# A two-layer graph network: the last five tiles of each layer are projected straight from the sums, under a stricter order check

## The chip, the cores and the metric

The kernel runs on one core of a Trainium2 chip. The metric is the device time of one execution in microseconds (us). The engines of the core are TensorE (PE, with its weight loads shown apart as PEld), VectorE (DVE), ScalarE (ACT), GpSimd (POOL) and SyncE (SP); each runs its own instruction queue in order, and they meet through semaphores.

## The reference

There are 6250 nodes with 512 features and 106,250 edges, sorted by their destination node (every node has a loop to itself). Each of two layers normalises the nodes, multiplies them with a 512x512 weight, and sums the weighted rows of the source nodes at the destination:

```python
h = jnp.maximum(_layernorm(x, axis=-1), 0.0)
x = x + _L0_gnn_ref(h, L0_gnn_weight, edge_weight, src, dst)
h = jnp.maximum(_layernorm(x, axis=-1), 0.0)
x = x + _L1_gnn_ref(h, L1_gnn_W, L1_gnn_b, edge_weight, src, dst)
return x
...
support = x @ W
msgs = support[edge_src] * edge_weight[:, None]
agg = jax.ops.segment_sum(msgs, edge_dst, num_segments=x.shape[0])
gc_out = agg + b
return jax.nn.relu(gc_out) + x      # layer 0 returns agg alone
```

The kernel sums first and multiplies with the weight afterwards, which is the same by linearity.

## The kernel before

**Units.** The edges are cut into 832 chunks of 128. Four chunks are a group (208 groups in a layer, numbered 0 to 207), four groups a block (52 blocks). The nodes are 49 tiles of 128 rows, numbered 0 to 48; tile 48 has 106 rows. Since the edges are sorted and a node has 17 edges on average, a group of 512 edges spans some 30 nodes, and its sums fit in a window of 42 columns.

**What happens to a group.** POOL issues four indirect DMAs (L453), each of which gathers the 128 source rows of a chunk from `h_dram` (a row is stored as two f16 halves) into one of 16 row buffers. Before the four it waits until the sums of the group four back are done (L449), which frees the buffers. DVE writes the four 0/weight matrices of the group three ahead (`make_hot`, L951). On PE, `add_up` (L714) does 8 matmuls of 512 columns for the group; ACT copies their result out of PSUM (L605, "evacuation" below); `fold_up` (L725) turns it with 4 small f32 matmuls, 8 records in the trace; DVE adds the result into the sums `aggT` (`add_in`, L970). `fold_up` of a group waits for its evacuation and for the `add_in` of the group before.

**What happens to a tile.** Once all groups that reach a tile are added, the tile's 512 sums are multiplied with the layer's weight (`product`, L689: 4 f32 matmuls of 512 columns, 8 records). In `project` the sums come from a staged copy that ACT makes (L568) and PE waits for that copy. The tile then ends on DVE and ACT. In layer 0 these are: step 1 (DVE L904, L906, L909: residual and moments), the root of the variance on ACT (L578), step 2 (DVE L912, L914), two normalised copies on ACT (L587, L588), step 3 (DVE L919, L922), and the stores to `h_dram` and `y_dram` by SP. In layer 1 they are step 1 (L929, the bias) and step 2 (L935, relu and residual), then the store of the output.

**The order of the work.** It is written out by hand, in pairs of blocks: three pairs without tiles, the pairs in which block number `bl` carries tile `bl` - 6, and a last pair (blocks 50 and 51, `last=True`) that carries tiles 44 to 46. Tiles 47 and 48 come after all groups (L750). The row buffers for tiles (`xt`, `pair`) are 3: two in turn and one for tile 48. Layer 1 gathers what layer 0 stored, so POOL begins it only when the last store of layer 0 has landed (L434).

**The order check.** The kernel reads the node of the first edge of each group (its base) and compares it with a table `low` (L368, L848). If one base is under its bound, or the edges are not sorted, a flag sends all engines into a general path (the `Else` branches), which handles one chunk after the other. The check is what permits a tile to be projected at its place.

## Time and profile before

| quantity | value |
| --- | --- |
| median of 3 runs | 2225.63 us (2223.25 to 2228.8) |
| profiled execution, its own time | 2222.4 us |
| its span in the trace | 2220.8 us |
| mean granted TensorE clock | 0.892 of full speed |
| PE busy | 1734.7 us, 78% |
| POOL busy | 1631.7 us, 73% |
| DVE busy | 868.1 us, 39% |
| ACT busy | 474.5 us, 21% |
| DMA | 239 GB/s on average over 2220.8 us |

The span is what the trace covers; the profiled execution took 1.6 us more than its span. Shares of busy time are averages over the whole span; what bounds a stretch is read from the waits in it.

### The profile page before, as it was taken

The numbers are of one execution on the slowest core, as the hardware profiler recorded it, in microseconds if no ns is written. First come the engines' busy times: TensorE is split into PE (matmuls) and PEld (weight loads), VectorE is DVE, ScalarE is ACT, GpSimd is POOL, SyncE is SP. The second block draws the span as 40 slices with busy tenths as digits, with TensorE's granted clock in tenths as the row PEclk, the third lists the DMA queues.
The fourth block names the chain that finished last, engine by engine and source line by source line (L and its number), as shares of the span: only waits on it lengthen the run. The fifth ranks groups of instructions, "written<-read, shape, count | busy, mean of one in ns | idle before, by whom it ended". The sixth has DMA issues, their size and how long they took to land.

```text
span 2220.8 us, 29685 instructions
## 1 busy us (share of the span) xinstructions
PE 1734.7 (78%) x7465; PEld 910.1 (41%) x7465; DVE 868.1 (39%) x2859; ACT 474.5 (21%) x810; POOL 1631.7 (73%) x1727
## 2 busy tenths in 40 slices
PE   1177888788888788788877788888878788888888
PEld 0033444444444434444434344444444444444444
DVE  8622344444444444443442233333333233333333
ACT  7411222222222222222221111111111111111111
POOL 6677777777777777777737777777777777777774
PEclk9988798989889998989887889989899989889898
DMA  8877788888888788878857777777777777777775
GB/s 312 292 211 209 239 253 248 250 244 253 252 253 244 246 252 252 248 243 253 252 171 216 210 229 238 230 237 239 238 236 231 238 239 236 232 237 238 238 237 169
DMA packets 179266, 529.83 MB, mean 239 GB/s; under 512 B 31498, under 2 KB 33988, under 8 KB 179242
## 3 DMA queue, kind: packets, MB, share of 16 engines
q0 software_dynamic: 133120, 436.31, 66.1%
q1 hardware_dynamic: 46122, 93.25, 11.6%
q8 instruction: 8, 0.13, 0.0%
q14 instruction: 16, 0.13, 0.0%
HBM read 478.24 MB, written 51.20 MB: 238 GB/s over the span
## 4 chain that ended last, share of the span: by engine, by line
PE 29%; POOL 26%; issue 20%; DMA 16%; DVE 5%; DVEq 1%; ACT 1%; SPq 1%; POOLq 0%; ACTq 0%
POOL rows L453 26%; DMA rows<-h_dram,idx_now 16%; PE ps L714 14%; PE ps L725 7%; PE ps L689 7%; DVE scratch L951 1%; DVE aggT L970 1%; DMA scratch<-in_x_dram 1%; DVE stats L800 1%; DVE scratch L818 1%; DVEq L951 0%; DVE stats L906 0%; DVE scratch L904 0%; ACT wmat L506 0%; DMA h_dram<-scratch 0%
## 5 line engine op out<-in xcount | busy, mean ns | idle before, releaser
L453 POOL DMA_INDIRECT rows<-h_dram,idx_now x1664 | 1572.7, 945 | 537.5 <-issue 503.4
L714 PE MATMUL ps<-rows,scratch 128*128 128x512 f16 x3328 | 993.4, 432 | 299.2 <-DMA rows<-h_dram,idx_now 292.5
L714 PEld LDWEIGHTS ps<-rows,scratch 128*128 128x128 bf16 x3328 | 317.8, 111 | 861.1 <-DMA rows<-h_dram,idx_now 522.4
L951 DVE SCALAR_TENSOR_TENSOR scratch<-ps,relT,w 128x126 bf16<-128x126 f32 x1676 | 465.7, 339 | 458.8 <-PE ps L714 407.5
L725 PEld LDWEIGHTS ps<-fold,scratch 128*128 128x128 f32 x3328 | 479.6, 212 | 231.2 <-ACT scratch L605 125.4
L725 PE MATMUL ps<-fold,scratch 128*128 128x42 f32 x3328 | 465.1, 294 | 128.9 <-DVE aggT L970 124.6
L605 ACT ACTIVATE scratch<-ps 128x512 f32<-128x512 f32 x416 | 247.4, 595 | 1406.3 <-PE ps L714 1406.3
L689 PE MATMUL ps<-wmat,scratch 128*128 128x512 f32 x752 | 368.4, 635 | 0.0
L970 DVE TENSOR_TENSOR aggT<-aggT,ps 128x168 f32 x416 | 133.8, 322 | 212.4 <-PE ps L725 211.8
L689 PEld LDWEIGHTS ps<-wmat,scratch 128*128 128x128 f32 x752 | 144.9, 203 | 148.5 <-issue 148.5
L904 DVE TENSOR_TENSOR scratch<-scratch,ps 128x512 f32<-128x512 f32 x49 | 33.7, 687 | 332.1 <-PE ps L689 332.1
L929 DVE TENSOR_TENSOR ps<-ps,scratch 128x512 f32<-128x512 f32 x49 | 34.3, 699 | 313.5 <-PE ps L689 313.5
L578 ACT ACTIVATE std<-mv,eps 128x1 f32<-128x1 f32 x49 | 14.4, 294 | 277.7 <-DVE mv L909 277.7
L568 ACT ACTIVATE scratch<-aggT 128x512 f32 (+1 forms) x94 | 58.7, 625 | 1.4 <-DVE aggT L970 1.4
L375 POOL TENSOR_TENSOR scratch<-wmat,scratch 128x512 f16<-128x512 f32 x24 | 27.7, 1155 | 28.1 <-DVE scratch L824 28.1
L587 ACT ACTIVATE ps<-scratch,shift,rstd 128x512 f32<-128x512 f32 x49 | 38.3, 782 | 24.3 <-DVE shift L914 24.3
L506 ACT ACTIVATE wmat<-scratch,shift,rstd 128x512 f32<-128x512 f32 x49 | 39.4, 804 | 12.0 <-DVE shift L812 12.0
L588 ACT ACTIVATE scratch<-scratch,shift,rstd 128x512 f16<-128x512 f32 x49 | 39.1, 798 | 0.0
L919 DVE TENSOR_TENSOR scratch<-ps,scratch 128x512 f16<-128x512 f32 x49 | 33.8, 691 | 6.1 <-ACT scratch L588 2.1
L906 DVE BATCH_NORM_STATS2 stats<-scratch 128x6 f32<-128x512 f32 x49 | 34.0, 695 | 1.7
L935 DVE SCALAR_TENSOR_TENSOR scratch<-ps,scratch 128x512 f32<-128x512 f32 x49 | 33.4, 681 | 0.1
L922 DVE SCALAR_TENSOR_TENSOR scratch<-ps,scratch 128x512 f32<-128x512 f32 x49 | 33.3, 680 | 0.0
(68 smaller groups left out, 264.0 us busy)
## 6 DMA issues: line engine op xcount, KB each, us to landing
rows<-h_dram,idx_now POOLq DMA_INDIRECT x1664, 3.8
scratch<-in_x_dram SPq DMA_DIRECT2D x24, 512.0 KB, 4.9
h_dram<-scratch SPq DMA_DIRECT2D x24, 512.0 KB, 3.6
scratch<-in_x_dram SPq DMA_DIRECT2D x48, 256.0 KB, 4.4
h_dram<-scratch SPq DMA_DIRECT2D x48, 256.0 KB, 3.9
y_dram<-scratch SPq DMA_DIRECT2D x48, 256.0 KB, 4.2
scratch<-y_dram SPq DMA_DIRECT2D x48, 256.0 KB, 6.2
out_dram<-scratch SPq DMA_DIRECT2D x48, 256.0 KB, 3.5
```

The lines of the kernel that those rows point to most:

```text
L453: pool.indirect_dma_start(out=rows[:, k, :], out_offset=None, in_=h_dram[l][:, :], in_offset=bass.IndirectOffsetOnAxis(ap=idx_now[:, m, k: ...
L506: ins = act.activation(o, ln_x[:, b, i, :], ACT.Relu, bias=shift[:, b, i:i + 1], scale=rstd[:, b, i:i + 1])
L568: act.activation(stage[:, b], aggT[:, :, bass.ds(t * P, P)], ACT.Copy).then_inc(s_stage, 1)
L587: act.activation(ht[:, par, :], xt[:, b, :], ACT.Relu, bias=shift[:, b, 0:1], scale=rstd[:, b, 0:1])
L588: act.activation(pair[:, b, 0:D], xt[:, b, :], ACT.Relu, bias=shift[:, b, 0:1], scale=rstd[:, b, 0:1]).then_inc(s_h, 1)
L605: act.activation(agg[:, q % 2, :], ps[:, q % 2, :], ACT.Copy).then_inc(s_evac, 1)
L689: last = nc.tensor.matmul(ps[:, 6 + b, :], sums(k), wmat[:, l, k, :], start=(k == 0), stop=(k == KD - 1))
L714: last = nc.tensor.matmul(ps[:, q % 2, :], hot3[:, q, c, :], rows[:, q * GC + c, part_ * D:(part_ + 1) * D], start=(c == 0 and part_ == 0) ...
L725: last = nc.tensor.matmul(ps[:, 4, k * WIN:(k + 1) * WIN], agg[:, q % 2, k * P:(k + 1) * P], fold[:, :], start=True, stop=True)
L929: nc.vector.tensor_tensor(ps[:, 6 + b, :], ps[:, 6 + b, :], bias_t, ALU.add).then_inc(s_x1, 1)
L951: last = nc.vector.scalar_tensor_tensor(out=hot3[:, q, k, 0:3 * WIN].rearrange("p (a j) -> p a j", a=3), in0=places, scalar=relT[:, bass.d ...
L970: nc.vector.tensor_tensor(cols, cols, ps[:, 4, 0:KD * WIN].rearrange("p (k j) -> p k j", k=KD), ALU.add).then_inc(s_add, 1)
```

## The change

Five things are changed.

1. The table `low` is stricter at its end: the bases of groups 203 and 204 must be at or above node 6016 (the first of tile 47), those of groups 205 to 207 at or above node 6144 (the first of tile 48). POOL writes the two bounds with two memsets after the table is made.
2. On PE, tiles 44 to 47 are projected straight from `aggT` in the last pair of blocks, each after a wait for the additions it needs; only tile 48 is left behind the last addition. The ACT copies of tiles 44 to 46 are gone.
3. In block 51 PE folds group 206 before it adds up group 207; before, group 207 was added up first.
4. DVE and ACT do the steps of tiles 46 and 47 earlier, some of them ahead of the last two groups.
5. A fourth buffer for tile rows holds tile 47, loaded at the start of the layer behind tile 48's.

```diff
-        xt = part(3 * D).rearrange("p (b d) -> p b d", b=3)
+        xt = part(4 * D).rearrange("p (b d) -> p b d", b=4)
...
                 load(l, TILES - 1, 2)
+                load(l, TILES - 2, 3)
...
+            pool.wait_ge(s_const, 10)
+            nc.gpsimd.memset(low[:, GROUPS - 5:GROUPS - 3], float((TILES - 2) * P)).then_inc(s_const, 1)
+            nc.gpsimd.memset(low[:, GROUPS - 3:GROUPS], float((TILES - 1) * P)).then_inc(s_const, 1)
...
-                            if take and not (last and m):
+                            if take and not last:
                                 stage_tile(n, m, t, START + l * GROUPS + GB * (bl - 1))
...
-                                if last and (m, q) in ((0, 2), (1, 0)):
-
-                                    stage_tile(n + 1, 1 - m, t + 1, START + l * GROUPS + GB * bl)
+                                if last and m and l == 0 and q == 2:
+
+                                    std_tile(n + 1, 0)
+                                    relu_tile(n + 1, 0, 16 * (PAIRS - 1))
+                                    std_tile(n + 2, 3)
...
+                    def project_at_once(t, groups):
+
+                        pe.wait_ge(s_add, START + l * GROUPS + groups)
+                        bank_free(l, t)
+                        product(l, t % 2, lambda k: aggT[:, k, t * P:(t + 1) * P])
...
-                                add_up(bl, q)
-                                if q or m:
-                                    fold_up(bl if q else bl - 1, (q - 1) % GB)
-                                if take and q == 1 and not (last and m):
+                                if last and m and q == GB - 1:
+                                    fold_up(bl, q - 1)
+                                    add_up(bl, q)
+                                else:
+                                    add_up(bl, q)
+                                    if q or m:
+                                        fold_up(bl if q else bl - 1, (q - 1) % GB)
+                                if take and not last and q == 1:
                                     project(l, l * TILES + bl - LAG, m)
-                                if last and (m, q) in ((0, 3), (1, 1)):
-
-                                    project(l, l * TILES + bl - LAG + 1, 1 - m)
+                                if last and (m, q) == (0, 1):
+                                    project_at_once(TILES - 5, GROUPS - 8)
+                                if last and (m, q) == (0, 2):
+                                    project_at_once(TILES - 4, GROUPS - 8)
+                                if last and (m, q) == (1, 0):
+                                    project_at_once(TILES - 3, GROUPS - 5)
+                                if last and (m, q) == (1, 1):
+                                    project_at_once(TILES - 2, GROUPS - 3)
...
-                    for t in (TILES - 2, TILES - 1):
-                        pe.wait_ge(s_add, START + (l + 1) * GROUPS)
-                        bank_free(l, t)
-                        product(l, t % 2, lambda k: aggT[:, k, t * P:(t + 1) * P])
+                    project_at_once(TILES - 1, GROUPS)
...
                             for q in range(GB):
-                                make_hot(l, bl * GB + q + AHEAD, (q + AHEAD) % GB)
+                                final = last and m and q == GB - 1
+                                if not final:
+                                    make_hot(l, bl * GB + q + AHEAD, (q + AHEAD) % GB)
...
-                                    ending(*((TILES - 4, q + 1) if q < 3 else (TILES - 3, 1)))
+                                    if q == 2:
+                                        ending(TILES - 3, 1)
+                                    if q < 3:
+                                        ending(TILES - 4, q + 1)
+                                    else:
+                                        ending(TILES - 3, 2)
...
+                                if final:
+                                    make_hot(l, bl * GB + q + AHEAD, (q + AHEAD) % GB)
                         add_in(2 * i + 1, GB - 2, base[2 * GB - 2])
                         if last:
-                            ending(TILES - 3, 2)
+                            ending(TILES - 2, 1)
+                            ending(TILES - 3, 3)
+                            ending(TILES - 2, 2)
                         add_in(2 * i + 1, GB - 1, base[2 * GB - 1])
...
-                    ending(TILES - 3, 3)
-                    ending(TILES - 2, 1)
-                    ending(TILES - 2, 2)
+                    ending(TILES - 2, 3)
                     ending(TILES - 1, 1)
                     ending(TILES - 1, 2)
-                    ending(TILES - 2, 3)
                     ending(TILES - 1, 3)
```

**PE, end of layer 0** (layer 1 has the same order). The rows run from `add_up` of group 203 to the last product before; a product is the 128x512 matmuls x4 with `wmat`, `add_up` the ones with `rows`, `fold_up` the ones with `fold`. Before:

```order
L714 MATMUL ps<-rows,scratch 128x512 x8
L725 MATMUL ps<-fold,scratch 128x42 x4
L689 MATMUL ps<-wmat,scratch 128x512 x4
L714 MATMUL ps<-rows,scratch 128x512 x8
L725 MATMUL ps<-fold,scratch 128x42 x4
L714 MATMUL ps<-rows,scratch 128x512 x8
L725 MATMUL ps<-fold,scratch 128x42 x4
L689 MATMUL ps<-wmat,scratch 128x512 x4
L714 MATMUL ps<-rows,scratch 128x512 x8
L725 MATMUL ps<-fold,scratch 128x42 x4
L714 MATMUL ps<-rows,scratch 128x512 x8
L725 MATMUL ps<-fold,scratch 128x42 x8
```

These are `add_up` 203, `fold_up` 202, tile 45, 204, fold 203, 205, fold 204, tile 46, 206, fold 205, 207, folds 206 and 207; then the products of tiles 47 and 48 follow in one row of x8. In the changed kernel, from `fold_up` of group 202 on:

```order
L739 MATMUL ps<-fold,scratch 128x42 x4
L728 MATMUL ps<-rows,scratch 128x512 x8
L739 MATMUL ps<-fold,scratch 128x42 x4
L703 MATMUL ps<-wmat,aggT 128x512 x4
L728 MATMUL ps<-rows,scratch 128x512 x8
L739 MATMUL ps<-fold,scratch 128x42 x4
L703 MATMUL ps<-wmat,aggT 128x512 x4
L728 MATMUL ps<-rows,scratch 128x512 x8
L739 MATMUL ps<-fold,scratch 128x42 x8
L728 MATMUL ps<-rows,scratch 128x512 x8
L739 MATMUL ps<-fold,scratch 128x42 x4
L703 MATMUL ps<-wmat,aggT 128x512 x4
```

These are fold 202, 204, fold 203, tile 46, 205, fold 204, tile 47, 206, folds 205 and 206, 207, fold 207, tile 48. Tile 45 stands ahead of `add_up` of group 203. The number of matmuls is the same.

**ACT, end of layer 0.** The rows run from the evacuation (L605, later L619) of group 206 to that of group 207 and what stands beside it; `std` is the root of the variance. Before, the two evacuations stand together:

```order
L605 ACTIVATE scratch<-ps 128x512 x2
L578 ACTIVATE std<-mv,eps 128x1
L587 ACTIVATE ps<-scratch,shift,rstd 128x512
L588 ACTIVATE scratch<-scratch,shift,rstd 128x512
L578 ACTIVATE std<-mv,eps 128x1
```

In the changed kernel:

```order
L619 ACTIVATE scratch<-ps 128x512
L592 ACTIVATE std<-mv,eps 128x1
L601 ACTIVATE ps<-scratch,shift,rstd 128x512
L602 ACTIVATE scratch<-scratch,shift,rstd 128x512
L592 ACTIVATE std<-mv,eps 128x1
L619 ACTIVATE scratch<-ps 128x512
```

The evacuation of group 207 now stands behind the root, the two copies of tile 46 and the root of tile 47.

**DVE, end of layer 0.** The rows run from `add_in` of group 205 to `add_in` of group 207 (L970, later L996). Before:

```order
L970 TENSOR_TENSOR aggT<-aggT,ps 128x4x42
L904 TENSOR_TENSOR scratch<-scratch,ps 128x512
L906 BN_STATS stats<-scratch 128x6
L909 BN_AGGR mv<-stats 128x2
L970 ISA
L970 TENSOR_TENSOR aggT<-aggT,ps 128x4x42
L912 RECIPROCAL rstd<-std 128x1
L914 SCALAR_TENSOR_TENSOR shift<-mv,rstd 128x1
L970 ISA
L970 TENSOR_TENSOR aggT<-aggT,ps 128x4x42
```

In the changed kernel, from `make_hot` (L977) of the group three ahead of 207 on:

```order
L977 SCALAR_TENSOR_TENSOR scratch<-ps,relT,w3 128x126 x4
L996 ISA
L996 TENSOR_TENSOR aggT<-aggT,ps 128x4x42
L930 TENSOR_TENSOR scratch<-scratch,ps 128x512
L932 BN_STATS stats<-scratch 128x6
L935 BN_AGGR mv<-stats 128x2
L945 TENSOR_TENSOR scratch<-ps,scratch 128x512
L948 SCALAR_TENSOR_TENSOR scratch<-ps,scratch 128x512
L938 RECIPROCAL rstd<-std 128x1
L940 SCALAR_TENSOR_TENSOR shift<-mv,rstd 128x1
L996 ISA
L996 TENSOR_TENSOR aggT<-aggT,ps 128x4x42
```

Between the additions of groups 206 and 207 now stand step 1 of tile 47, step 3 of tile 46 and step 2 of tile 47; before it was step 2 of tile 46 alone.

## Rows read from the trace of the kernel before

**Rows 1.** Gathers, line L453: duration ns min/median/max, first and last start; landing.
```profile
L453 POOL DMA_INDIRECT rows<-h_dram,idx_now x1664: 942/946/1120, 92.4 to 2197.8; - x185
...
DMA to landing us min/median/max: 3.4/3.8/7.1
```

**Rows 2.** Timeline of POOL between the layers: start us, us, instruction, idle before.
```profile
1127.18 0.95 POOL L453 DMA_INDIRECT rows<-h_dram,idx_now  x1 [0.30 <-issue]
...
1130.94 0.95 POOL L453 DMA_INDIRECT rows<-h_dram,idx_now  x1 [0.30 <-issue]
...
1159.44 0.94 POOL L453 DMA_INDIRECT rows<-h_dram,idx_now  x1 [27.56 <-issue]
```

**Rows 3.** Timeline of PE, end of layer 0.
```profile
1122.78 3.68 PE L689 MATMUL ps<-wmat,scratch 128*128 128x512 f32 x8
1126.30 1.89 PE L714 MATMUL ps<-rows,scratch 128*128 128x512 f16 x8
1128.03 0.98 PE L725 MATMUL ps<-fold,scratch 128*128 128x42 f32 x8
1128.84 1.90 PE L714 MATMUL ps<-rows,scratch 128*128 128x512 f16 x8
...
1140.77 1.06 PE L725 MATMUL ps<-fold,scratch 128*128 128x42 f32 x8 [0.61 <-DVE aggT L970]
1142.35 8.83 PE L689 MATMUL ps<-wmat,aggT 128*128 128x512 f32 x16 [0.52 <-DVE aggT L970]
```

**Rows 4.** Stretches of layer 0's end: us, busy us of PE, PEld, DVE, ACT, POOL; PE clock; DMA share, GB/s.
```profile
1123.00:1140.00 17.00, 17.00 (x80) 9.58 (x79) 9.04 (x27) 4.63 (x9) 6.75 (x8) 1.00 0.68 226
1140.00:1143.00 3.00, 1.87 (x12) 1.42 (x12) 1.42 (x5) 1.68 (x3) 0.00 (x0) 1.00 0.00 0
1143.00:1146.00 3.00, 3.00 (x5) 1.08 (x4) 0.76 (x2) 0.00 (x0) 0.00 (x0) 0.51 0.45 175
```

**Rows 5.** Timeline of DVE, end of layer 0.
```profile
1130.78 1.12 DVE L951 SCALAR_TENSOR_TENSOR scratch<-ps,relT,w 128x126 bf16<-128x126 f32 x4 [0.90 <-PE ps L714]
1131.81 0.32 DVE L970 TENSOR_TENSOR aggT<-aggT,ps 128x168 f32 x1
...
1147.78 0.69 DVE L904 TENSOR_TENSOR scratch<-scratch,ps 128x512 f32<-128x512 f32 x1 [4.02 <-PE ps L689]
...
1149.34 0.18 DVE L909 BATCH_NORM_AGGREGATE mv<-stats 128x2 f32<-128x6 f32 x1
...
1151.21 0.69 DVE L904 TENSOR_TENSOR scratch<-scratch,ps 128x512 f32<-128x512 f32 x1 [0.97 <-PE ps L689]
```

**Rows 6.** Timeline of ACT, end of layer 0.
```profile
1139.38 0.60 ACT L605 ACTIVATE scratch<-ps 128x512 f32<-128x512 f32 x1 [1.95 <-PE ps L714]
1139.87 0.29 ACT L578 ACTIVATE std<-mv,eps 128x1 f32<-128x1 f32 x1
```

**Rows 7.** Timeline of PE, end of layer 1.
```profile
2188.45 1.89 PE L714 MATMUL ps<-rows,scratch 128*128 128x512 f16 x8
...
2202.64 0.60 PE L714 MATMUL ps<-rows,scratch 128*128 128x512 f16 x2 [1.25 <-DMA rows<-h_dram,idx_now]
...
2204.67 1.91 PE L725 MATMUL ps<-fold,scratch 128*128 128x42 f32 x8 [0.61 <-DVE aggT L970]
2207.10 9.26 PE L689 MATMUL ps<-wmat,aggT 128*128 128x512 f32 x16 [0.52 <-DVE aggT L970]
```

**Rows 8.** Timeline of DVE, end of layer 1.
```profile
2212.96 0.70 DVE L929 TENSOR_TENSOR ps<-ps,scratch 128x512 f32<-128x512 f32 x1 [5.92 <-PE ps L689]
...
2216.39 0.70 DVE L929 TENSOR_TENSOR ps<-ps,scratch 128x512 f32<-128x512 f32 x1 [2.01 <-PE ps L689]
```

**Rows 9.** Stretches with a lowered PE clock, columns as in group 4.
```profile
1100.00:1105.00 5.00, 4.38 (x19) 3.77 (x19) 0.66 (x2) 1.11 (x2) 3.78 (x5) 0.50 0.94 302
1105.00:1110.00 5.00, 5.00 (x15) 1.95 (x14) 2.31 (x9) 0.60 (x1) 3.79 (x5) 0.61 0.86 280
```

**Rows 10.** The page's line on all DMA.
```profile
DMA packets 179266, 529.83 MB, mean 239 GB/s; under 512 B 31498, under 2 KB 33988, under 8 KB 179242
```

92 lines of the change are left out of this document (50 added, 42 removed).

## The prediction

> **What bounds the kernel now.** I looked first at the gathers by their line. 1664 of them start between 92.4 and 2197.8 us, each takes POOL 946 ns, and a row lands 3.8 us later in the median [rows 1]. In the timeline of POOL they follow each other with 0.30 us between them, so one every 1.25 us [rows 2]; 832 of them are 1040 us for a layer. The body of a layer therefore goes at POOL's pace, and the change touches no gather. What it can reach are two pieces: the gap between the layers, from POOL's last gather of layer 0 (1130.94) to its first of layer 1 (1159.44), idle 27.56 us [rows 2], and the end behind the last gather of layer 1 (2197.8, rows 1) up to 2220.8, the span.
>
> Next the timeline of PE in these two pieces. Layer 0: PE is busy without a gap from 1123 to 1140 at full clock (17.00 of 17.00 us) [rows 4], though POOL has ended its gathers at 1131.9. So PE has a backlog: its own work sets the end there, not the rows. Then it waits 0.61 us for an addition, folds group 207, waits 0.52 us for the last addition, and does tiles 47 and 48 in 8.83 us [rows 3]. DVE takes up tile 48 at 1151.21 [rows 5]. Everything after that (the steps of tile 48, its store, POOL's restart at 1159.44) is left alone by the change. Layer 1: PE waits only 1.25 us for the last row (start 2202.64), then 0.61 and 0.52 us for additions, and does both tiles in 9.26 us from 2207.10 [rows 7]; DVE takes up tile 48 at 2216.39 [rows 8]. So the two numbers to forecast are where 1151.21 and 2216.39 go to.
>
> **The change, part by part.** The point that decides: no matmul goes away. The product of tile 47 moves from behind the last addition to ahead of groups 206 and 207, but on a PE that has a backlog it then delays these groups by its own length. It is hidden only so far as PE had idle time there.
>
> Slots of PE at full clock, from start to start [rows 3]: a product 3.52 (1122.78 to 1126.30), `add_up` 1.73 (1126.30 to 1128.03), `fold_up` 0.81 (1128.03 to 1128.84). DVE: four `make_hot` instructions 1.1 us, begun 0.2 us after the `add_up` they wait for; `add_in` 0.32; step 1 of a tile in layer 0 1.74 (1147.78 to the end of L909 at 1149.52) [rows 5]; step 2, two tiny instructions, 0.35, and step 3, two passes over 512 columns as L904 is one, 1.35, as estimates. ACT: evacuation 0.60, root 0.29 [rows 6].
>
> *Layer 0.* Tile 45 and group 203 trade places; by 1126.30 the same work is done. From there in the new order: add 204, fold 203, tile 46, add 205, fold 204 end at 1126.30 + 1.73 + 0.81 + 3.52 + 1.73 + 0.81 = 1134.9. Tile 47 has to wait for `add_in` of group 204. That stands on DVE behind `make_hot` (1134.3 to 1135.35) and ends at 1135.7: a new stall of 0.8 us. Tile 47 then ends at 1139.2, add 206 at 1140.95, fold 205 at 1141.75. Fold 206, which before had the `add_up` of 207 ahead of it as cover, waits for `add_in` of 205: 0.55 us, start 1142.3. Add 207 ends at 1144.9. Its evacuation stands on ACT behind the root of tile 47, and that waits for DVE: `add_in` 205 to 1142.2, step 2 of tile 46 to 1142.55, `make_hot` to 1143.65, `add_in` 206 to 1143.95, step 1 of tile 47 to 1145.7. So the root ends at 1146.05, the evacuation at 1146.6, and PE stalls 1.75 us before fold 207 (1146.65 to 1147.5). On DVE step 3 of tile 46 and step 2 of tile 47 end at 1147.35, in time; `add_in` 207 ends at 1147.9. Tile 48 starts at 1147.95 and ends at 1151.45 at full clock. Before: 1151.21. The new stalls are 0.8 + 0.55 + 1.75 + 0.45 = 3.55 us. Before, tile 47 started at 1142.35, and its work ahead of it (one product, four `add_up`, five `fold_up` from 1126.30) would have ended at 1140.8, so there were 1.55: 2.0 us more now. What is gained is clock: before, the two tiles took 1151.21 - 1142.35 = 8.86 us where 2 x 3.52 = 7.04 would be full speed, 1.8 lost, since the clock fell to 0.51 between 1143 and 1146 [rows 4].
>
> That clock is the unknown. If it stays full, layer 0 ends 0.2 us later. If tile 48 meets a fall like that one (1.8 us lost) it ends 2.0 later. If all of tile 48 runs at half clock (3.5 lost), 3.7 later. PE now pauses four times for 0.45 to 1.75 us within 13 us, where before two or three pauses were followed by a fall, so I take the middle: 2.0 later.
>
> *Layer 1.* POOL is closer to the end here, yet PE is again nearly without a gap: at 2188.45 [rows 7] the same work is done in either order. Then add 204, fold 203, tile 46, add 205, fold 204 end at 2188.45 + 8.6 = 2197.05; tile 47 waits for `add_in` 204 until 2197.9 (0.85), ends at 2201.4; add 206 at 2203.15, fold 205 at 2203.95, a wait of 0.55 for `add_in` 205, fold 206 to 2205.3, add 207 to 2207.05. All rows have been there since 2202.64. There is no root on ACT in this layer, so the evacuation ends at 2207.85; DVE has done both steps of tile 47 by 2207.9. Fold 207 to 2208.75, `add_in` to 2209.2, tile 48 from 2209.25 to 2212.75. Before 2216.39: 3.6 us earlier. Most of this is clock again: before, fold 207 took 1.91 instead of 1.06 and tile 47 5.86 (2207.10 to 2212.96) instead of 3.52, 3.2 us together [rows 7, 8]; the rest is the 1.25 us wait for rows, now filled, less the new stalls. If the clock falls once for tile 48, 1.8 earlier; if all of it is at half clock, 0.1 earlier. I take 1.8 earlier.
>
> *The rest.* The two memsets on POOL come in a stretch where it waits for the first tiles: nothing. The ACT copies of tiles 44 to 46 go, but ACT was not waited for there: nothing. Tile 45 ahead of group 203 makes that sum 3.5 us later (1125.5); POOL needs it for the first gather of group 207 at 1127.18 [rows 2], so 1.7 us are left, and even a late gather would land before 1143, when PE comes to it. The load of tile 47 moves to the head of the layer: 256 KB are 1 us of DMA at the mean 239 GB/s [rows 10], and there POOL goes at its 1.25 us whether rows are late or not; 0, at most 1 us a layer.
>
> *Sum.* 2.0 - 1.8 = +0.2 us on the profiled execution of 2222.4. That one lies 3.2 us under the median of 2225.63, to which the difference is added: **2225.8 us**. Ends: full clock in both tails 0.2 - 3.6 = -3.4; all of tile 48 at half clock in both 3.7 - 0.1 = +3.6, and 2 us more for two head loads.
>
> **The rivals.**
>
> *Tile 47 leaves the end altogether.* Then each layer ends earlier by the time until DVE had it: 1147.78 - 1142.35 = 5.4 and 2212.96 - 2207.10 = 5.9 [rows 3, 5, 7, 8], 11.3 us in sum, 2214.3 us. For it: in layer 1 there is a wait for rows to put it in. Against it: that wait is 1.25 us, and in layer 0 there is none from 1123 to 1140 [rows 4]. It would need gaps in PE's record that the timeline doesn't show. 5%.
>
> *The clock falls early and stays down (slower).* Place: the first new stall, ahead of tile 47. Behind it lie two products, two `add_up`, three `fold_up`: 7.04 + 3.46 + 2.43 = 12.9 us at full clock, and so 12.9 us more in each layer if all of it ran at half. From -3.4 it takes 10 us lost in both tails together, 20 us of low clock, to be over 0.3% slower; with all of both low the difference is 0.2 - 3.6 + 25.8 = +22.4, which is 2248. For it: a stretch of 10 us below full clock stands in this trace with PE busy almost throughout, 1100 to 1110 [rows 9]. Against it: the fall from 1143 cost 1.8 us in all, with 8.8 us of work to fall on. I price it in the middle at 10 us low per layer, 5 us lost in each: -3.4 + 10 = +6.6, 2232 us. 7%.
> Around 1140 the clock is full through 3 us in which PE is busy for 1.87, and lowered right after them [rows 4]. The Trainium skill says of this, in "TensorE: Matmul & The Clock Gate", section "A second HAM failure mode: psum-queue depth-cycling", that a PE which pauses briefly between groups of matmuls while PSUM is turned over can swing between half and full clock; the trace agrees with its 0.51 after the pauses. By that rule the four pauses of the new order are worse than the one long product they replace, which is this rival.
>
> *The stricter check fails* and the general path runs: 1664 chunks one after the other with a gather of at least 0.95 + 3.4 us each [rows 1], over 7 ms. With the inputs of the reference the first nodes of groups 203 to 207 are 6116, 6145, 6175, 6203 and 6233; all are above their bounds. Under 1%.
>
> *The pace of the gathers moves* by 4 ns of 1250 (the loops of SP, the buffers' places): 1664 x 4 ns = 6.7 us to either side. Nothing in the diff touches POOL's loop. 2% to each side.
>
> **How the numbers follow.** My forecast, a difference between -3.4 and +5.6 us, has 84%. A measurement of this kernel tells from no change about 0.3%, 6.7 us; the whole of that range is within it. Faster by more: tile 47 off the end 5% and the pace 2%, 7%. Slower by more: clock 7%, pace and check 2%, 9%. The runs shown spread by 5.5 us, so the range that holds 8 in 10 is 2220.0 to 2231.5.
>
> **What would show it.** In the new trace PE should still be without a gap into block 51 in both layers; tile 47's product should start about 1135.7 and 2197.9, each after some 0.8 us of waiting for `aggT`; in layer 0 the evacuation of group 207 should start over 1 us after its sums, right behind the root of tile 47. DVE should take up tile 48 between 1151 and 1155 and between 2212.8 and 2216.3, the clock of the last product deciding where. POOL's first gather of layer 1 should be within 0.2 and 3.7 us after 1159.44. The forecast is wrong if the last row of group 207 is waited for in layer 0, if the stall before tile 47 is above 2 us, or if POOL's pace leaves 1.25 us.

## The result, and the profile after

| | before | changed |
| --- | --- | --- |
| median | 2226.62 us (2222.57 to 2228.8, 22 runs) | 2220.46 us (2216.33 to 2224.78, 22 runs) |
| ratio | | 0.9976, 95% interval 0.9970 to 0.9983 |
| profiled execution: its own time, its span | 2222.4, 2220.8 us | 2220.96, 2219.4 us |

By the ratio the change makes the kernel faster by 0.24%, some 5.3 us (the two medians alone differ by 6.2); a second measurement gave 0.9970 (0.9959 to 0.9981), some 6.7 us. The forecast was no change, +0.2 us. The effect is under the 0.3% that the prediction took as the limit of a measurement, but with this many runs it is clear of noise.

The page of the changed kernel has the same matmuls and all but the same shares of busy time:

```profile
span 2219.4 us, 29648 instructions
...
PE 1734.7 (78%) x7465; PEld 913.5 (41%) x7465; DVE 866.6 (39%) x2859; ACT 471.4 (21%) x804; POOL 1636.2 (74%) x1729
...
L467 POOL DMA_INDIRECT rows<-h_dram,idx_now x1664 | 1577.0, 948 | 536.3 <-issue 502.5
```

PE's 1734.7 us are those of before to the tenth. POOL is busier by 4.5 us, since a gather took 948 ns on average instead of 945; whether the change does that is a question for the experiments.

The two pieces that the prediction looked at, in the timeline of POOL, which answers to [rows 2]:

```profile
1134.00 0.95 POOL L467 DMA_INDIRECT rows<-h_dram,idx_now  x1 [0.31 <-issue]
1160.79 0.94 POOL L467 DMA_INDIRECT rows<-h_dram,idx_now  x1 [25.84 <-issue]
```

From the start of the last gather of layer 0 to the first of layer 1 it is now 26.79 us; before it was 1159.44 - 1130.94 = 28.50. I call this distance the gap, and the one from the start of the last gather (2201.55) to the end of the span (2219.4) the tail: 17.85 us now, 2220.8 - 2197.84 = 22.96 before. Both together are 6.8 us shorter, while the spans differ by 1.4 only, because the gathers of the two layers took 4.7 us longer together (1040.9 and 1040.8 against 1038.6 and 1038.4 from first to last) and began 0.7 us later.

PE at the end of layer 0, from the product of tile 46 on, answers to [rows 3]:

```profile
1127.72 3.68 PE L703 MATMUL ps<-wmat,aggT 128*128 128x512 f32 x8
...
1134.57 3.70 PE L703 MATMUL ps<-wmat,aggT 128*128 128x512 f32 x8 [0.63 <-DVE aggT L996]
1138.11 1.89 PE L728 MATMUL ps<-rows,scratch 128*128 128x512 f16 x8
...
1141.43 1.06 PE L739 MATMUL ps<-fold,scratch 128*128 128x42 f32 x8 [0.61 <-DVE aggT L996]
1142.32 1.90 PE L728 MATMUL ps<-rows,scratch 128*128 128x512 f16 x8
1145.47 1.09 PE L739 MATMUL ps<-fold,scratch 128*128 128x42 f32 x8 [1.26 <-ACT scratch L619]
1147.08 5.40 PE L703 MATMUL ps<-wmat,aggT 128*128 128x512 f32 x8 [0.52 <-DVE aggT L996]
```

Read in order: tile 46, a pause, tile 47, group 206, folds 205 and (after a pause) 206, group 207, a pause for ACT, fold 207, a pause, tile 48. All four pauses are where the prediction put them. The one of 1.26 us comes from ACT, where the root of tile 47 (L592) holds up the evacuation (L619), as against [rows 6]:

```profile
1142.31 0.80 ACT L602 ACTIVATE scratch<-scratch,shift,rstd 128x512 f16<-128x512 f32 x1
1144.64 0.29 ACT L592 ACTIVATE std<-mv,eps 128x1 f32<-128x1 f32 x1 [1.53 <-DVE mv L935]
1144.84 0.58 ACT L619 ACTIVATE scratch<-ps 128x512 f32<-128x512 f32 x1
```

The same on PE in layer 1, which answers to [rows 7]:

```profile
2199.40 3.70 PE L703 MATMUL ps<-wmat,aggT 128*128 128x512 f32 x8 [0.63 <-DVE aggT L996]
...
2206.26 1.06 PE L739 MATMUL ps<-fold,scratch 128*128 128x42 f32 x8 [0.61 <-DVE aggT L996]
...
2209.73 1.09 PE L739 MATMUL ps<-fold,scratch 128*128 128x42 f32 x8 [0.69 <-ACT scratch L619]
2211.34 3.70 PE L703 MATMUL ps<-wmat,aggT 128*128 128x512 f32 x8 [0.52 <-DVE aggT L996]
```

Two stretches of the changed kernel (columns as in [rows 4]) show the clock under tile 48, first layer 0, then layer 1:

```profile
1147.00:1150.00 3.00, 2.92 (x5) 1.19 (x6) 1.31 (x3) 0.60 (x1) 0.00 (x0) 0.64 0.35 135
...
2211.00:2215.00 4.00, 3.66 (x8) 1.44 (x8) 0.28 (x1) 0.00 (x0) 0.00 (x0) 1.00 0.01 3
```

In layer 0 the clock falls and the product takes 5.40 us, in layer 1 it stays full and it takes 3.70.

### The profile page after: what moved, and what is told of

Same layout as the page of the kernel before. It is cut to its first block, busy times and chain, and to the rows that moved or that the text cites. A ratio compares the mean times of both kernels' runs of the same rounds, so it can differ in the third digit from the quotient of the medians.

```text
span 2219.4 us, 29648 instructions
## 1 busy us (share of the span) xinstructions
PE 1734.7 (78%) x7465; PEld 913.5 (41%) x7465; DVE 866.6 (39%) x2859; ACT 471.4 (21%) x804; POOL 1636.2 (74%) x1729
## 4 chain that ended last, share of the span: by engine, by line
POOL 30%; PE 26%; issue 22%; DMA 14%; DVE 5%; DVEq 1%; ACT 1%; SPq 1%; POOLq 0%; ACTq 0%
POOL rows L467 29%; DMA rows<-h_dram,idx_now 13%; PE ps L728 12%; PE ps L739 7%; PE ps L703 7%; DVE scratch L977 1%; DVE aggT L996 1%; DMA scratch<-in_x_dram 1%; DVE stats L826 1%; DVE scratch L844 1%; DVE stats L932 0%; DVE scratch L930 0%; DVEq L977 0%; ACT wmat L520 0%; DVEq L1011 0%
## 5 line engine op out<-in xcount | busy, mean ns | idle before, releaser
L977 DVE SCALAR_TENSOR_TENSOR scratch<-ps,relT,w 128x126 bf16<-128x126 f32 x1676 | 465.9, 340 | 461.3 <-PE ps L728 409.6
L619 ACT ACTIVATE scratch<-ps 128x512 f32<-128x512 f32 x416 | 247.5, 595 | 1408.7 <-PE ps L728 1408.7
L703 PE MATMUL ps<-wmat,scratch 128*128 128x512 f32 x704 | 348.9, 641 | 0.0
L996 DVE TENSOR_TENSOR aggT<-aggT,ps 128x168 f32 x416 | 134.0, 322 | 223.7 <-PE ps L739 223.4
L703 PEld LDWEIGHTS ps<-wmat,scratch 128*128 128x128 f32 x704 | 136.9, 205 | 141.9 <-issue 141.9
L592 ACT ACTIVATE std<-mv,eps 128x1 f32<-128x1 f32 x49 | 14.4, 294 | 284.8 <-DVE mv L935 284.8
L703 PE MATMUL ps<-wmat,aggT 128*128 128x512 f32 x80 | 38.6, 627 | 2.3 <-DVE aggT L996 2.3
L932 DVE BATCH_NORM_STATS2 stats<-scratch 128x6 f32<-128x512 f32 x49 | 34.0, 695 | 1.7
L826 DVE BATCH_NORM_STATS2 stats<-scratch 128x6 f32<-128x512 f32 x49 | 31.4, 679 | 5.3 <-DMA scratch<-in_x_dram 5.2
```

Source lines behind the costliest of these rows:

```text
L619: act.activation(agg[:, q % 2, :], ps[:, q % 2, :], ACT.Copy).then_inc(s_evac, 1)
L703: last = nc.tensor.matmul(ps[:, 6 + b, :], sums(k), wmat[:, l, k, :], start=(k == 0), stop=(k == KD - 1))
L826: last = nc.vector.bn_stats(stats[:, b, i, :], ln_x[:, b, i, :])
L977: last = nc.vector.scalar_tensor_tensor(out=hot3[:, q, k, 0:3 * WIN].rearrange("p (a j) -> p a j", a=3), in0=places, scalar=relT[:, bass.d ...
L996: nc.vector.tensor_tensor(cols, cols, ps[:, 4, 0:KD * WIN].rearrange("p (k j) -> p k j", k=KD), ALU.add).then_inc(s_add, 1)
```

## The experiments

Eighteen runs were made, of thirteen kernels, the two originals among them. All ratios are to the kernel before on the same chip, with the 95% interval. Gap and tail are read from the one profiled execution of each run as above. The last column is the time in us of the product or products behind the last addition, in layer 0 / layer 1; before, these are tiles 47 and 48, in the changed kernel tile 48 alone. "Trace only" means that the kernel ran once, for its profile.

| run | ratio | gap, tail, sum (us) | product(s) behind the last addition |
| --- | --- | --- | --- |
| before, first trace | 1 | 28.50, 22.96, 51.5 | 8.83 / 9.26 (two) |
| before, second trace | trace only | 28.40, 21.10, 49.5 | 9.89 / 8.83 (two) |
| before, third trace | trace only | 29.69, 22.95, 52.6 | 9.73 / 9.71 (two) |
| changed, first trace | 0.9976 (0.9970 to 0.9983) | 26.79, 17.85, 44.6 | 5.40 / 3.70 |
| changed, second trace | trace only | 27.10, 17.31, 44.4 | 3.70 / 3.70 |
| changed, third trace | 0.9970 (0.9959 to 0.9981) | 23.44, 17.08, 40.5 | 3.70 / 3.70 |

Theory at the start (A): in most executions PE waits for rows in the last pair of blocks, and tile 47 fills these waits. Rivals: (B) the end loses less to a lowered clock; (C) the gain is from the other edits. (A) and (B) do not exclude each other.

**1. Tile 47 back behind the last addition, both layers.** On PE (with the steps on DVE and the root on ACT moved back too):

```diff
-                                if last and (m, q) == (1, 1):
+                                if last and (m, q) == (1, 1) and l not in (0, 1):
                                     project_at_once(TILES - 2, GROUPS - 3)
...
+                    if l in (0, 1):
+                        project_at_once(TILES - 2, GROUPS)
                     project_at_once(TILES - 1, GROUPS)
```

> The changed kernel with tile 47's product put back behind the last addition in both layers (its steps on DVE and its root on ACT too); everything else of the change stays. Theory A (PE has, in most executions, waits for rows near the end of a layer; the product of tile 47 fills them and so leaves the end): the gain goes, ratio to the kernel before 0.9990 to 1.0005. Theory B (the product's length is not hidden, but the tail behind the last addition holds one product instead of two and loses less to a lowered clock): the ratio also rises, and DVE takes up tile 48 with the last product at a lowered clock. Theory C (the gain of 0.24% comes from the rest: no staged copies, the fourth buffer, group 206 folded before group 207 is added up): ratio stays at 0.997 to 0.998.

Measured: 0.9994 (0.9985 to 1.0003). Gap and tail 23.78 and 19.19. The gain is gone, so (C) falls as the main cause: without tile 47's move the other edits bring 1.3 us, not told from nothing. This run does not tell (A) from (B), since moving tile 47 back undoes both. The trace did not fit the timed runs: it came from the fastest of the executions, and its two last products ran at full clock, unlike any trace of the kernel before:

```profile
1139.65 7.13 PE L706 MATMUL ps<-wmat,aggT 128*128 128x512 f32 x16 [0.52 <-DVE aggT L1001]
```

**2. The same in layer 0 only** (`l in (0,)` at these places).

> As the run before, but only in layer 0; layer 1 is as in the changed kernel. If both layers bring the same, the ratio is 0.9987. My schedule gave layer 0 a loss of 0.2 to 3.7 us by the change and layer 1 a gain of 0.1 to 3.6: by it this kernel is at least as fast as the changed one, ratio 0.9965 to 0.9976. Theory A: between the changed kernel and the one before, 0.9982 to 0.9992.

Measured: 0.9979 (0.9968 to 0.9989); gap 25.51, tail 17.75. The gain is all but whole. So tile 47's move is worth 0.0015 of the ratio, 3.3 us, in layer 1 (this run against the first), and 0.0003 in layer 0 (the changed kernel against this run); each of these differences is uncertain by some 3 us. That points to layer 1 as the one that gains more, as the prediction had said, but does not show it.

**3. Group 207 added up ahead of the fold of 206, as before**, all else as changed:

```diff
-                                if last and m and q == GB - 1:
-                                    fold_up(bl, q - 1)
-                                    add_up(bl, q)
-                                else:
-                                    add_up(bl, q)
-                                    if q or m:
-                                        fold_up(bl if q else bl - 1, (q - 1) % GB)
+                                add_up(bl, q)
+                                if q or m:
+                                    fold_up(bl if q else bl - 1, (q - 1) % GB)
```

> The changed kernel with group 207 added up ahead of the fold of group 206 on PE, as before; all else as changed. The fold then has cover: the 0.61 us that PE waits ahead of fold 206 in the trace go in both layers where the rows of 207 are there in time, 0.6 to 1.2 us in sum. Where the last row is waited for, the fold of 206 (0.81) comes behind it instead. Theory C in its part on this order: ratio 0.9985 or more. Theories A and B: 0.9971 to 0.9980, hardly to be told from the changed kernel.

Measured: 0.9988 (0.9980 to 0.9997); gap 27.16, tail 18.93. Slower than the changed kernel by some 2.6 us with an uncertainty as large; in the trace tile 48 met a lowered clock in both layers (5.46 and 5.29 us). I had expected no difference or a small gain. This run changes more than the order of two pieces on PE, though. In layer 0 the evacuation of group 207 still stands on ACT behind the root of tile 47, and that root now waits for a fold of 206 which comes one `add_up` later. On ACT, then on PE:

```profile
1141.91 0.29 ACT L592 ACTIVATE std<-mv,eps 128x1 f32<-128x1 f32 x1 [2.42 <-DVE mv L931]
1142.11 0.58 ACT L619 ACTIVATE scratch<-ps 128x512 f32<-128x512 f32 x1
...
1142.74 1.93 PE L739 MATMUL ps<-fold,scratch 128*128 128x42 f32 x8 [2.98 <-ACT scratch L619]
```

PE waits 2.98 us there, against 0.61 + 1.26 us in the changed kernel, so the 2.6 us can't be put down to the cover of the fold alone.

**4. The kernel before, with tile 46's product twice.** It puts 3.5 us more on PE per layer at the place into which the change moves work, without anything else:

```diff
+                if twice:
+                    for k in range(KD):
+                        nc.tensor.matmul(ps[:, 6 + b, :], sums(k), wmat[:, l, k, :],
+                                         start=(k == 0), stop=(k == KD - 1))
```

> The kernel before, with the product of tile 46 done twice at its place between groups 205 and 206 in both layers (the second writes the same result): 3.5 us more work on PE per layer at just the place into which the change moves work. My prediction's step that PE has a backlog there, so that work put ahead of the last groups moves the end by its own length: +3.5 per layer, 7 us, ratio 1.0032. Theory A (waits for rows hide it): 0 to +2 us, ratio 1.0000 to 1.0010.

Measured: 1.0006 (0.9997 to 1.0015), +1.3 us (at most 3.3) for 7.0 us of work. This is the direct test of the step on which my forecast stood, and it fell: more than half of a product put there costs no time. The trace of this run had gap 30.12 and tail 26.38, much more than that; a second trace follows below.

**5 and 6. Both kernels with a small extra matmul ahead of each group**, in all blocks that carry tiles but the last pair, to keep the clock up on the way into it:

```diff
+                        if busy:
+                            pe.wait_ge(s_wld, 48)
+                            nc.tensor.matmul(ps[:, q % 2, 0:3 * P], ident[:, :], wmat[:, 0, 0, 0:3 * P],
+                                             start=True, stop=True)
```

> The changed kernel with one more f32 matmul of 384 columns (some 0.65 us at full clock) ahead of each group's sums in all blocks that carry tiles but the last pair; its result is overwritten. It is meant to keep PE's clock up on the way into the last pair of blocks, so that the order of the last pair can be judged without the chance of a lowered clock just ahead of it. If the state in which PE enters the last pair is set by the clock, layer gap (last gather to first gather of the next layer) and tail (last gather to end) come out short and alike from run to run: by my schedule at full clock DVE takes up tile 48 about 16.6 us after the start of the last gather in layer 0 and 13.5 in layer 1; ratio 0.995 to 0.998. If the extra work only makes a backlog, ratio over 1.000.

> The kernel before with the same extra matmul. At full clock tiles 47 and 48 take 7.0 us behind the last addition: DVE takes up tile 48 some 15.3 us after the start of the last gather in both layers. My schedule then says of the change: layer 0 no gain or up to 1.5 us worse, layer 1 about 1.8 us better. If so, this kernel is within 2 us of the changed one with the same matmul. If instead the gain of 0.24% is in the order itself, the difference of 5 us stays between this and the run before it.

Measured: 0.9977 (0.9967 to 0.9987) for the changed kernel, 1.0002 (0.9993 to 1.0011) for the one before, with a mean granted clock of 0.957 and 0.953 where the kernels without it have some 0.89. So the gain of the order, 0.0025 with an uncertainty of 0.0014, is there with a high clock on the way in too: it isn't a matter of the clock ahead of the last pair. The changed kernel did not keep full clock at both ends here: its last product took 3.70 us in layer 0 and 5.40 in layer 1. And a higher clock over the whole kernel buys nothing, which fits a body that goes at POOL's pace. In the kernel before the last products met the fall even so (10.01 us in layer 0):

```profile
1137.22 0.61 PE L718 MATMUL ps<-rows,scratch 128*128 128x512 f16 x2 [2.00 <-DMA rows<-h_dram,idx_now]
...
1143.14 10.01 PE L689 MATMUL ps<-wmat,aggT 128*128 128x512 f32 x16 [0.52 <-DVE aggT L974]
```

**7. Tile 47's root behind the evacuation of group 207**, on the changed kernel:

```diff
                                     relu_tile(n + 1, 0, 16 * (PAIRS - 1))
+                                if last and m and l == 0 and q == 3:
                                     std_tile(n + 2, 3)
```

> The changed kernel with tile 47's root on ACT behind the evacuation of group 207 in layer 0 (as the changed trace shows it, the evacuation starts 0.6 us after its sums are ready, held back by the root). My schedule: 0.6 us less in layer 0's gap, nothing in layer 1; ratio 0.9965 to 0.9978, not to be told from the changed kernel by time alone, but in the trace PE's wait ahead of the fold of group 207 goes from 1.26 to 0.69 us.

Measured: 0.9975 (0.9966 to 0.9985); gap 23.97, tail 17.48. The pause goes from 1.26 to 0.69 as expected, and the time doesn't show it:

```profile
1141.27 1.09 PE L740 MATMUL ps<-fold,scratch 128*128 128x42 f32 x8 [0.69 <-ACT scratch L619]
```

**8. The kernel before, unchanged, for a second trace.**

> The kernel before, unchanged, for a second trace. If the pace of the gathers (1038.4 us from first to last gather of a layer in the first trace, 1040.8 in the changed kernel's) is chance, it lies anywhere between 1038 and 1041 here. If my reading of the end in the first trace was spoilt by a chance fall of the clock (0.60 and 0.66 in the ten microseconds that lie 30 to 20 us ahead of the last gather), PE enters the last pair earlier here and waits for rows in it.

Measured, by the trace alone: gap 28.40, tail 21.10, and 1040.4 and 1040.1 us from first to last gather of the two layers. The pace of the first trace, 1038.6, is therefore chance, and so is the 1040.9 of the changed kernel. And PE in the last pair, at the end of layer 0 and then of layer 1:

```profile
1128.86 0.61 PE L714 MATMUL ps<-rows,scratch 128*128 128x512 f16 x2 [1.54 <-DMA rows<-h_dram,idx_now]
...
1138.74 0.60 PE L714 MATMUL ps<-rows,scratch 128*128 128x512 f16 x2 [1.53 <-DMA rows<-h_dram,idx_now]
1139.80 0.60 PE L714 MATMUL ps<-rows,scratch 128*128 128x512 f16 x2 [0.45 <-DMA rows<-h_dram,idx_now]
...
1143.69 9.89 PE L689 MATMUL ps<-wmat,aggT 128*128 128x512 f32 x16 [0.52 <-DVE aggT L970]
...
2186.44 0.60 PE L714 MATMUL ps<-rows,scratch 128*128 128x512 f16 x2 [1.35 <-DMA rows<-h_dram,idx_now]
...
2206.39 0.60 PE L714 MATMUL ps<-rows,scratch 128*128 128x512 f16 x2 [0.60 <-DMA rows<-h_dram,idx_now]
2210.00 8.83 PE L689 MATMUL ps<-wmat,aggT 128*128 128x512 f32 x16 [0.52 <-DVE aggT L970]
```

In layer 0 PE waits 1.54 + 1.53 + 0.45 = 3.5 us for rows from group 203 on, where the first trace had no wait at all [rows 3, 4]. In that first execution the clock had been low at 1100 to 1110 [rows 9], and PE came late into the last pair; the third trace, below, shows how much that made. In layer 1 the first wait shown, 1.35 us, is for rows of group 203 itself. The product of tile 45 stands behind it, and the change puts that product ahead of it.

**9. The kernel before with one edit of the change, fold 206 ahead of group 207** (the reverse of the diff of experiment 3).

> The kernel before with one edit of the change alone: PE folds group 206 ahead of adding up group 207 in block 51. In all five traces so far with 207 added up first, PE's last products (behind the last addition) met a lowered clock in both layers; with the fold first 8 of 10 ends ran at full clock. Theory D (the order of these two decides whether the clock falls on the last products, since it spreads PE's pauses and puts work between them): products of tiles 47 and 48 take about 7.1 us instead of 8.8 to 10, some 2 us less per layer, ratio 0.9975 to 0.9988. Rival (the earlier product of tile 47 is what gains, the order of the fold costs its uncovered wait): ratio 0.9995 to 1.0005.

Measured: 0.9991 (0.9982 to 1.0000). Theory D, that this order keeps the clock up, falls: both ends met the fall.

```profile
1140.40 8.83 PE L689 MATMUL ps<-wmat,aggT 128*128 128x512 f32 x16 [0.52 <-DVE aggT L974]
...
2205.84 8.83 PE L689 MATMUL ps<-wmat,aggT 128*128 128x512 f32 x16 [0.52 <-DVE aggT L974]
```

The order brings some 2 us by itself, and its interval ends at nothing. A reason may be that the fold of 206 goes into the wait for the last rows where these are late; that is argued, not shown. I had priced the order as a loss of cover.

**10. The kernel before with PE's two last pauses filled:**

```diff
+                        if last:
+                            fill(0, 384)
                         fold_up(2 * i + 1, GB - 1)
+                        if last:
+                            fill(0, 256)
```

> The kernel before, order unchanged, with one f32 matmul of 384 columns ahead of the fold of group 207 and one of 256 columns behind it in each layer, into sums that are not needed any more: they fill PE's two pauses of 0.61 and 0.52 us. Theory E (the pauses just ahead of the last products are what lowers the clock): products of 47 and 48 in about 7.1 us, 2 us less per layer, ratio 0.9975 to 0.9990. If the waits for the last rows, which come earlier, are what lowers it: products 8.8 us or more as before, ratio 1.0000 to 1.0004.

Measured: 0.9990 (0.9981 to 0.9999). The two layers went apart:

```profile
1136.42 1.89 PE L714 MATMUL ps<-rows,scratch 128*128 128x512 f16 x4 [2.66 <-DMA rows<-h_dram,idx_now]
...
1143.65 8.22 PE L689 MATMUL ps<-wmat,aggT 128*128 128x512 f32 x16
...
2206.34 7.13 PE L689 MATMUL ps<-wmat,aggT 128*128 128x512 f32 x16
```

In layer 1 the two products ran at full clock, in 7.13 us. In layer 0 a wait of 2.66 us for rows stood ahead of the sums of group 207, and the clock was low under the filled pauses already (0.50 from 1136 to 1143). So the two pauses can't be all that lowers the clock; the longer wait for rows may be what did it there, which one trace doesn't show. The earlier product of tile 47 takes the waits for rows away, but not the pauses: the changed kernel has four.

**11. The changed kernel with the root behind and its four pauses filled** in the same way.

> The changed kernel with tile 47's root behind the evacuation of group 207 and with extra matmuls (256 to 384 columns) in its four short pauses: ahead of tile 47, of fold 206, of fold 207 and of tile 48. If the clock is what is left, both ends stay at full clock in every run: ratio 0.9960 to 0.9973. If the clock is full there anyway, or the extra matmuls delay as much as they save: 0.9973 to 0.9985.

Measured: 0.9960 (0.9946 to 0.9973) from few runs, so it was timed again beside the changed kernel:

> The version that came out fastest (the changed kernel with the root behind the evacuation and the pauses filled), once more beside the changed kernel on the same chip: ratio 0.9960 again, and 0.0010 to 0.0020 under that of the changed kernel; full clock under the last product in both layers. If its first figure was chance, the two ratios agree within 0.0005.

> The changed kernel beside it: ratio 0.9970 to 0.9983 as in the first measurement, gap and tail near 44.5 us in sum as in its two traces.

Measured on one chip: 0.9968 (0.9955 to 0.9982) with the pauses filled, 0.9970 (0.9959 to 0.9981) for the changed kernel. The first figure was chance in part; filling the pauses is not shown to be worth anything beyond the change. Both ends ran at full clock in both traces of it (sums 40.0 and 41.5 us), but so they did in the third trace of the changed kernel (40.5). The last product of layer 0 starts without a pause:

```profile
1132.66 3.70 PE L704 MATMUL ps<-wmat,aggT 128*128 128x512 f32 x8
...
1144.60 3.70 PE L704 MATMUL ps<-wmat,aggT 128*128 128x512 f32 x8
```

**12. The changed kernel, a second trace.**

> The changed kernel once more, for a second trace: PE's state when it enters the last pair, the waits for rows in it (none in the first trace from group 203 on in layer 0), and the clock under the last product. By theory D full clock in at least one layer.

Measured: gap 27.10, tail 17.31, full clock under tile 48 in both layers. In layer 0 PE entered late here (clock 0.71 from 30 to 20 us ahead of the last gather), and the gap is long in spite of the full clock at its end.

**13. The changed kernel with tile 47's product twice, at its new place:**

```diff
+                        if t == TILES - 2:
+                            for k in range(KD):
+                                nc.tensor.matmul(ps[:, 6 + t % 2, :], aggT[:, k, t * P:(t + 1) * P],
+                                                 wmat[:, l, k, :], start=(k == 0), stop=(k == KD - 1))
```

> The changed kernel with the product of tile 47 done twice at its new place, ahead of group 206, in both layers: 3.5 us more on PE in each. If PE has a backlog there (my prediction's step), the ends move by 3.5 us each, 7 in sum: ratio 0.9976 + 0.0032 = 1.0008. If waits for rows still cover half of it: 0.9990 to 0.9995. If all: 0.9976.

Measured: 1.0012 (1.0002 to 1.0022), 0.0036 or 8 us over the changed kernel, for 7 us of work. In the changed kernel nothing covers a further product: the waits are used up. None of its three traces has a wait for rows from group 203 on, in either layer. In the trace of this run the two products stand back to back:

```profile
1132.89 3.70 PE L750 MATMUL ps<-wmat,aggT 128*128 128x512 f32 x8 [0.63 <-DVE aggT L1000]
1136.42 3.60 PE L703 MATMUL ps<-wmat,aggT 128*128 128x512 f32 x8
```

**14 to 16. Second traces of experiments 4 and 1, and a third of the kernel before.**

> The kernel before with tile 46's product twice, a second trace. The first trace had gap and tail at 56.5 us in sum, 5 to 7 over the two traces of the kernel before, while eleven timed runs had it only 1.3 us slower. If the first trace was at the slow end by chance, the sum is about 52 here; if the timed difference is the odd one, 56 again.

> The changed kernel with tile 47 behind the last addition in both layers, a second trace. The first had full clock for both last products and gap and tail at 43.0 us in sum, while eleven timed runs had it only 1.3 us faster than the kernel before. If the clock of the last products is chance in this kernel, it is lowered in at least one layer here and the sum is about 48; if not, 43 again.

> The kernel before, a third trace: gap near 28.4 and tail 21 to 23 us as in the first two, and the last products at 8.8 us or more in both layers.

Measured: with tile 46 twice 25.52 and 23.40, sum 48.9 after 56.5. With tile 47 back 26.39 and 20.43, sum 46.8 after 43.0, now with the clock lowered under both ends (8.83 us each). The kernel before 29.69 and 22.95, with 9.73 and 9.71 us behind the last addition.

The third trace of the kernel before has its last gather of layer 0 where the first has it (1130.98 against 1130.94), so the two can be laid side by side. In both PE folds the same group at 1096.7 and 1096.8. Then the clock is low in the first [rows 9], and full in the third:

```profile
1100.00:1105.00 5.00, 3.96 (x23) 2.19 (x22) 2.88 (x11) 1.24 (x3) 3.78 (x5) 1.00 0.94 289
1105.00:1110.00 5.00, 4.38 (x18) 2.45 (x19) 0.00 (x0) 0.60 (x1) 3.78 (x5) 1.00 0.88 287
...
1121.27 1.89 PE L714 MATMUL ps<-rows,scratch 128*128 128x512 f16 x8
...
1136.35 0.60 PE L714 MATMUL ps<-rows,scratch 128*128 128x512 f16 x2 [2.28 <-DMA rows<-h_dram,idx_now]
```

The third reaches `add_up` of group 204 at 1121.27, the first at 1126.30, 5.0 us later [rows 3]. Of these, 3.4 us are there by 1114, and the rest comes from a second lowered stretch at 1118 to 1122, where the sums of a group took 3.08 us instead of 1.90. The one that comes early then waits 3.1 us for rows (2.28 of them in the row above). So the backlog of the first trace came from a lowered clock.

In the second trace of experiment 4 the doubled product of layer 0 costs no time: the last products start 10.1 us after the last gather's start, where the three traces of the kernel before have 10.2 to 11.7. They also ran at full clock, in the same order and behind the same two pauses:

```profile
1140.95 7.13 PE L693 MATMUL ps<-wmat,aggT 128*128 128x512 f32 x16 [0.52 <-DVE aggT L974]
```

In layer 1 they start 10.3 us after it (8.0 to 9.3 before) and take 8.75. So the 1.3 us of experiment 4 hold both covered work and what the clock did in its executions, and the runs don't separate the two.

One trace of one kernel places gap and tail no better than 3 to 8 us in sum; the timed runs decide between kernels, and traces show the mechanism only where several agree. For tile 47 back the two traces (45 us on average) still stand 6 us lower than those of the kernel before (51.2), where 1.3 us of gain was timed; that stays open.

## Why the prediction was wrong

**What held.** The place of the effect did: the gathers' pace sets the body, and only the gap and the tail moved. The pauses of the new order came out nearly as worked: 0.63 ahead of tile 47 (forecast 0.8), 0.61 ahead of fold 206 (0.55), 1.26 ahead of fold 207 in layer 0 and 0.69 in layer 1 (1.75 and 0.85), 0.52 ahead of tile 48 (0.45). From `add_up` of group 204 to the product of tile 48 the forecast has 1147.95 - 1126.30 = 21.65 us in layer 0 and 2209.25 - 2188.45 = 20.8 in layer 1; the three traces of the changed kernel have 21.9 each time, and 21.95, 21.3 and 21.3. The fast path was taken, with 1664 gathers.

Most signs that the prediction named held as well, and none occurred of those that it said would show it wrong. For the times of the ends this was luck. In the first trace of the changed kernel DVE took up tile 48 at 1152.52 and 2215.08, and the first gather of layer 1 came at 1160.79, all inside the stretches given. But the last gathers of that execution came 3.1 and 3.7 us later than in the trace the forecast was made from, and only counted from them is the end seen to be short. The median of 2220.46 also lies just inside the stated 2220.0 to 2231.5, while the gain itself is beyond the -3.4 us at the lower end of the forecast.

**The step that failed** is "by 1126.30 the same work is done" (and 2188.45 in layer 1), taken as the state of PE from which all else was reckoned: a backlog on PE at the entry of the last pair, read from one execution. In the second and third trace of the kernel before PE waits there for rows, up to 3.5 us in a layer, and experiment 4 shows by time that two products placed there, 7.0 us of work, cost 1.3 us. The first trace came from an execution in which the clock had been low some 20 to 30 us before the last gather of layer 0 and once more some 10 us before it, so PE was late there by 5.0 us against the third trace. The chance of the rival that rested on these waits was put at 5% because they were not in that one trace.

Counted from the start of the last gather, the forecast had PE at `add_up` of group 204 4.6 us ahead of it in layer 0 and 9.4 in layer 1. In the changed kernel it was there 8.8, 6.9 and 10.5 us ahead in layer 0, and 12.2, 12.2 and 12.3 in layer 1. In layer 1 the kernel before has 9.4, 10.8 and 9.3, so there "the same work is done in either order" failed too: with tile 45 ahead of group 203 PE is earlier by some 2.4 us. It has the same 12.1 in both traces of experiment 1, where tile 47 is back, so this is not tile 47's doing. The wait of 1.35 us for rows of group 203 in experiment 8 is one place into which tile 45 now goes; no run takes this edit by itself.

The size can be read from three traces of each kernel. Behind the last addition, from the start of the product to DVE's take-up of tile 48, on average:

| us, mean of three | layer 0 before | changed | layer 1 before | changed |
| --- | --- | --- | --- | --- |
| last gather's start to first product behind the last addition | 11.1 | 13.2 | 8.7 | 9.3 |
| from there to DVE's take-up of tile 48 | 9.5 | 4.3 | 9.3 | 3.7 |

- *What is given back.* Tile 47 ahead of group 206 makes the last product start 2.1 and 0.7 us later. I had forecast 1147.95 - 1142.35 = 5.6 and 2209.25 - 2207.10 = 2.15. This term was too large by 5 us in sum, and it is the larger of the two mis-sized ones: 4.3 of the 7.0 us of product are not given back. In layer 0 the first trace had no waits to cover them; in layer 1 it had 1.4 us, which the forecast counted.
- *The clock.* At full clock two products are 7.04 us and one 3.52, to which the time until DVE starts adds 0.2. Before, 2.1 to 2.3 us a layer went on the fall; now 0.6 in layer 0 and none in layer 1. I had kept 1.8 us of loss in each layer for the changed kernel, 3.0 too much in sum. (I had also set the end of a product against DVE's take-up, which comes 0.2 us later; put right, the forecast would have been +0.6.) It was named as the unknown, and "PE now pauses four times ... so I take the middle" was the wrong choice.
- *Sum.* (4.3 - 9.5) + (3.7 - 9.3) + 2.1 + 0.6 = -8.1 us from the traces; timed -5.3 and -6.7. Both are far from +0.2, and the traces have their own scatter of some 4 us. Of the 8.1 us, 4.3 are work that is no longer behind the last addition and 3.8 are clock: theories A and B both hold, in about equal parts by these traces. How the timed gain divides between them no run shows.
- *The fold of 206 ahead of group 207* was costed as a lost cover. Experiment 9 has it as a gain of some 2 us, at the edge of its interval; in experiment 3 the evacuation behind the root is mixed in.

**The rivals.** "Tile 47 leaves the end altogether" (11.3 us) is as far from the first timed figure as the forecast is (6.0 and 5.5 us), and nearer to the second and to the traces: the last product starts later by 2.8 us in sum, which it left out. "The clock falls early and stays down" did not happen in any of the traces of the changed kernel. The Trainium skill ("TensorE: Matmul & The Clock Gate", section "A second HAM failure mode: psum-queue depth-cycling") has PE swinging between half and full clock when it pauses briefly between groups of matmuls. I had turned this against the change. Here the last product of the changed kernel ran at full clock in 5 of 6 ends behind four pauses of 0.5 to 1.3 us, and those of the kernel before in none of 6, behind two pauses and, in five of them, waits for rows of up to 2.3 us. So here more pauses did not mean a lower clock, and the measurement decides.

**What stays open.** Which of PE's pauses lowers the clock under the last products: neither the fold's order (experiment 9) nor the last two pauses (experiment 10, one layer of two) is it alone. The order of the kernel before ended once at full clock, in layer 0 of experiment 4's second trace, and that of the changed kernel twice at a lowered one (layer 0 of its first trace, layer 1 of experiment 5), so the order makes full clock likelier and doesn't settle it. Open too is what the edits ahead of tile 47 bring by themselves.

## What to carry to other kernels

Where a queue's backlog decides whether moved work is hidden, one profile is one draw: take a second and a third of the unchanged kernel, or add a dummy piece of the same work at the new place and time it. Here 7 us of such work cost 1.3 us before the change and 8 us after it, each uncertain by some 2 to 3 us, which says both that the move pays and that a further one would not. Measure ends from the last event of the engine that sets the pace, not from the start of the span, or scatter in the body hides them.

## What the runs showed of the hardware

- POOL's 832 gathers of a layer take either 1038.3 to 1039.3 us or 1040.1 to 1040.9 from first to last start, in all kernels, and both layers of an execution go alike. That made 3.9 us between two executions of the kernel before and up to 5.1 us between any two, nearly as large as the effect studied here. A gather lasts 945 to 946 ns on average in the short case and 947 to 948 in the long one.
- With one more matmul per group the granted clock of the changed kernel rose from 0.89 to 0.957 on average in the profiled execution, and the time stayed (0.9977 against 0.9976).
